# Spectral matmuls moved from the end of attention layer 0 to the routing stage, weight loads reordered, idle matmuls removed

## What was changed

The four `spectral` products leave the drain of layer 0 and stand after the first two routing matmuls and the transposes of layer 1's context, writing to `pt_ps`; their results go back into the buffers of the spectral weights. The 16 matmuls of the matrix stand behind the last expert tile. `w1` of tile t + 3 is loaded ahead of `b2` of tile t + 2, where it was loaded one turn later behind it. Both `keep_warm` calls are gone. The returned expert outputs land in the `w1` buffers.

```diff
-        y_all = wide[:, Y0:Y0 + NT * D].rearrange("p (b j d) -> p b j d", b=B, d=D)
+        y_all = w1_sb[:, 0:NT * D].rearrange("p (b j d) -> p b j d", b=B, d=D)
...
-        arT = xn_sb[:, :, :]
-        aiT = qT_sb[:, :, :, :].rearrange("p b c n -> p b (c n)")
+        arT, aiT = wfr, wfi
...
             load_b2(0, 0)
             load_b2(1, 1)
 
+            load_w1_tile(2, 0)
+
             def turn(t, parity):
-                load_w1_tile(t + 2, parity)
+                if not isinstance(t, int) or t + 3 < MT:
+                    load_w1_tile(t + 3, 1 - parity)
                 load_b2(t + 2, parity)
...
                 def step(j, k):
-                    if l == 0 and isinstance(j, int) and 0 <= 4 * j + k - UNITS - 3 < 2 * DC:
-                        spectral((4 * j + k - UNITS - 3) // DC, (4 * j + k - UNITS - 3) % DC)
...
+                        if l == 1 and isinstance(j, int) and 4 * j + k == LAG_T:
+                            pe.wait_ge(m_ready, 1)
...
             nc.tensor.matmul(o_ps[:, 1, P:2 * P], cst[:, C_ONE:C_ONE + P], rt[:, 2, :],
                              start=True, stop=True).then_inc(route_done, 1)
+            turn_context(1)
             pe.wait_ge(L[0]["pt_ev"], UNITS)
-            pe.wait_ge(ar_ev, 2)
-            for oc in range(DC):
-                n = 0
-                for w, f in ((arT, dft[0]), (aiT, dft[2])):
-                    ...
-            i.then_inc(m_done, 1)
-            prepare(1)
+            for part in range(2):
+                for oc in range(DC):
+                    spectral(part, oc)
+            project_keys(1)
             for t in range(NT):
...
             i.then_inc(route_done, 1)
+            pe.wait_ge(ar_ev, 2)
             prepare_values(1, 1)
-            pe.wait_ge(m_ready, 1)
             prepare_values(1, 0)
             pe.wait_ge(w2_in, 16 * NE)
             pe.wait_ge(L[1]["kbd_ready"], QH)
-
-            def keep_warm(n):
-                for i in range(n):
-                    nc.tensor.matmul(out_ps[:, 0:D], ident, cst[:, C_ID:C_ID + D], start=True, stop=True)
-
-            keep_warm(24)
...
             expert_turns(pe, turn)
             outputs(MT - 1, (MT - 1) % 2, expert(MT - 1))
-            keep_warm(24)
+            for oc in range(DC):
+                n = 0
+                for w, f in ((arT, dft[0]), (aiT, dft[2])):
+                    for ic in range(DC):
+                        i = nc.tensor.matmul(pt_ps[:, 0, oc * D:(oc + 1) * D], w[:, ic, oc * P:(oc + 1) * P],
+                                             f[:, ic, :], start=(n == 0), stop=(n == 2 * DC - 1))
+                        n += 1
+            i.then_inc(m_done, 1)
             attend(1)
```

More of the change, by code:

```diff
@@ L142, in flamingo_kernel @@
         w2_sb = wide[:, 0:NE * FC * D]
-        Y0 = NJ // 2 * PAIR - NT * D
-        y_all = wide[:, Y0:Y0 + NT * D].rearrange("p (b j d) -> p b j d", b=B, d=D)
+        y_all = w1_sb[:, 0:NT * D].rearrange("p (b j d) -> p b j d", b=B, d=D)
         NQ = HEADS // QH
@@ L411, in _, with turn_context @@
         def _(pe):
-            def prepare(l):
+            def turn_context(l):
                 s = L[l]
-                wk = wkT if l == 0 else wk1
                 pe.wait_ge(ctx_in if l == 0 else ctx1_in, 16)
-                if l == 1:
-                    pe.wait_ge(ar_ev, 2)
                 for c in range(DC):
@@ L424, in prepare, with project_keys @@
                 t.then_inc(s["ctx_T"], 1)
+            def project_keys(l):
+                s = L[l]
+                wk = wkT if l == 0 else wk1
                 pe.wait_ge(s["ctx_ev"], 1)
@@ L429, in prepare @@
                     pe.wait_ge(l1w_in, 16 * 2)
-                    pe.wait_ge(m_done, 1)
                 for oc in range(DC):
@@ L458, in spectral @@
                     for ic in range(DC):
-                        i = nc.tensor.matmul(score_ps[:, part, oc * D:(oc + 1) * D], w[:, ic, oc * P:(oc + 1) * P],
+                        i = nc.tensor.matmul(pt_ps[:, part, oc * D:(oc + 1) * D], w[:, ic, oc * P:(oc + 1) * P],
                                              f[:, ic, :], start=(n == 0), stop=(n == 2 * DC - 1))
@@ L610, in _ @@
             turn_weights(0, 2)
-            prepare(0)
+            turn_context(0)
+            project_keys(0)
             attend(0)
@@ L736, in step @@
                 def step(j, k):
[L737 to L740, removed]
                     if k % 2 == 0:
@@ L810, in _ @@
             attend(0)
-            act.wait_ge(m_done, 1)
-            nc.scalar.activation(m_sb[:, :, :].rearrange("p c n -> p (c n)"), pt_ps[:, 0, :], ACT.Copy,
-                                 scale=1.0 / D).then_inc(m_ready, 1)
             keep_context(1)
+            act.wait_ge(ar_done, 2 * DC)
+            copy(arT.rearrange("p b n -> p (b n)"), pt_ps[:, 0, :], ar_ev)
+            copy(aiT.rearrange("p b n -> p (b n)"), pt_ps[:, 1, :], ar_ev)
             def keep_xs(t):
@@ L843, in _ @@
             expert_turns(act, turn)
+            act.wait_ge(m_done, 1)
+            nc.scalar.activation(m_sb[:, :, :].rearrange("p c n -> p (c n)"), pt_ps[:, 0, :], ACT.Copy,
+                                 scale=1.0 / D).then_inc(m_ready, 1)
             attend(1)
@@ L952, in _ @@
                 pool.wait_ge(xn_stored[b], 16 * NJ)
-            pool.wait_ge(m_done, 1)
             for t in range(4):
```

## What the kernel has to compute

```python
x = x + tanh(g_xattn[0]) * L0_xattn(layernorm(x), ctx, ctx, bias, mask, ...)
x = x + tanh(g_ffn[0])   * L0_ffn(layernorm(x), gate_w, gate_b, expert_bias, w1, b1, w2, b2)
x = x + tanh(g_xattn[1]) * L1_xattn(layernorm(x), ctx, ctx, ...)
x = x + tanh(g_ffn[1])   * L1_ffn(layernorm(x), w_freq_real, w_freq_imag, bias)

def L0_ffn(x, ...):
    top_idx = argmax(x @ gate_w.T + gate_b + expert_bias)          # one of 8 experts
    for e in range(8):
        h = relu(x @ w1[e] + b1[e])                                # 256 -> 1024
        out += (top_idx == e) * (h @ w2[e] + b2[e])                # 1024 -> 256
def L1_ffn(x, w_freq_real, w_freq_imag, bias):
    y_freq = fft(x) @ complex(w_freq_real, w_freq_imag)
    return real(ifft(y_freq)) + bias
```

## Baseline

| what | value |
|---|---|
| median of 3 executions | 560.76 us (560.62 to 561.93) |
| profiled execution: its time, its span | 557.4 us, 555.6 us |
| busy TensorE matmul / VectorE / ScalarE / GpSimd | 495.3 / 296.1 / 202.2 / 219.7 us |
| mean granted TensorE clock | 0.975 of full speed |
| granted clock, 160 to 165, 165 to 170, 170 to 175 us | 0.51, 0.81, 1.00 |
| granted clock, 175 to 180, 180 to 185, 185 to 190 us | 0.72, 0.60, 1.00 |
| granted clock, 400 to 405, 405 to 415, 415 to 420 us | 0.75, 0.50, 0.89 |
| transfer of `w1` on the chain that ended last | 9% of the span |
| TensorE idle between 204 and 388 us until a `w1` load landed | 9.9 us, 8 times |
| VectorE ends layer 1's first two normalised tiles | 397.4 and 398.3 us |

### Profiler output for the unedited kernel

One profiled execution on the slowest core, in us unless ns is written; L12 is line 12 of the kernel. 1 busy time (PEld: TensorE's weight loads), 2 busy tenths in 40 slices (PEclk: granted clock), 3 DMA queues, 4 the chain that ended last, 5 costly groups with the idle time before them and its releaser, 6 DMA issues.

```text
span 555.6 us, 10857 instructions
## 1 busy us (share of the span) xinstructions
PE 495.3 (89%) x3357; PEld 437.7 (79%) x3358; DVE 296.1 (53%) x687; ACT 202.2 (36%) x485; POOL 219.7 (40%) x302
## 2 busy tenths in 40 slices
PE   1879999999997999988988999998879999999984
PEld 1757888888776889987888988897769888889873
DVE  0567998898633804411212111211378988898744
ACT  2125556556421112211211221120147756656631
POOL 4399989989510102322222222211321433333222
PEclk9999999999978899999999999999959999999999
DMA  7999505044151235546545545650400000000001
GB/s 196 275 320 298 163 21 171 9 128 137 52 165 62 76 124 181 172 164 203 189 153 178 203 151 176 196 185 34 160 1 0 2 21 16 13 19 20 10 21 38
DMA packets 50809, 65.34 MB, mean 118 GB/s; under 512 B 4926, under 2 KB 42298, under 8 KB 50778
## 3 DMA queue, kind: packets, MB, share of 16 engines
q1 hardware_dynamic: 44954, 56.09, 32.0%
q0 software_dynamic: 2416, 6.43, 3.6%
q10 hardware_dynamic: 3408, 2.44, 1.4%
HBM read 57.73 MB, written 7.21 MB: 117 GB/s over the span
## 4 chain that ended last, share of the span: by engine, by line
PE 63%; DMA 12%; DVE 9%; issue 5%; SPq 3%; POOL 3%; ACT 3%; DVEq 1%; ACTq 0%; POOLq 0%
PE o_ps L678 9%; DMA w_sb<-in_L_ffn_w_dram 9%; PE o_ps L577 9%; PE pt_ps L667 8%; PE in_ps L478 5%; PE pt_ps L545 5%; PE out_ps L563 5%; PE out_ps L645 4%; PE out_ps L555 3%; PE score_ps L667 3%; PE score_ps L521 3%; DMA wide<-in_fside_Bx16xSxS_dram 2%; PE score_ps L517 2%; PE out_ps L534 2%; PE score_ps L459 2%
## 5 line engine op out<-in xcount | busy, mean ns | idle before, releaser
L678 PE MATMUL o_ps<-wide,hT 128*128 x368 | 83.3, 379 | 0.8 <-DVE ys_sb L1311 0.8
L577 PEld LDWEIGHTS o_ps<-vblk,pt_sb 124*128 124x128 f32 x640 | 79.5, 193 | 1.5
L577 PE MATMUL o_ps<-vblk,pt_sb 124*128 124x51 f32 x640 | 78.4, 270 | 0.0
L678 PEld LDWEIGHTS o_ps<-wide,hT 128*128 128x128 f32 x368 | 68.1, 190 | 9.5 <-issue 1.2
L759 ACT ACTIVATE s_sb<-s_sb 128x616 f32<-128x616 f32 x64 | 45.9, 717 | 42.4 <-POOL s_sb L915 40.3
L850 POOL DMA_INDIRECT xn_sb<-normed_x,row_u x23 | 22.4, 974 | 87.2 <-PE in_ps L653 69.3
L856 POOL DMA_INDIRECT expert_y<-ys_sb,row_u x23 | 23.3, 1011 | 84.9 <-DVE ys_sb L1311 84.9
L703 ACT ACTIVATE pt_sb<-pt_ps 124x640 f32<-124x640 f32 x64 | 44.6, 697 | 23.2 <-PE pt_ps L545 22.9
L667 PEld LDWEIGHTS pt_ps<-xnT_sb,w_sb 128*128 128x128 f32 x352 | 40.1, 192 | 14.7 <-DMA w_sb<-in_L_ffn_w_dram 13.4
L667 PE MATMUL pt_ps<-xnT_sb,w_sb 128*128 128x128 f32 x352 | 42.2, 278 | 10.5 <-DMA w_sb<-in_L_ffn_w_dram 9.9
L545 PE MATMUL pt_ps<-cst,s_sb 128*124 128x128 f32 x320 | 46.8, 278 | 1.8 <-ACT pt_sb L703 1.8
(11 more groups left out here) (168 smaller groups left out, 855.1 us busy)
## 6 DMA issues: line engine op xcount, KB each, us to landing
w_sb<-in_L_ffn_w_dram SPq DMA_DIRECT2D x23, 1024.0 KB, 6.2
wide<-in_fside_Bx16xSxS_dram SPq DMA_DIRECT2D x8, 1232.0 KB, 12.1
wide<-in_L_ffn_w_dram SPq DMA_DIRECT2D x8, 1024.0 KB, 7.0
wide<-expert_y SPq DMA_DIRECT2D x8, 256.0 KB, 3.9
out_dram<-x_sb SPq DMA_DIRECT2D x16, 128.0 KB, 1.9
b2t_sb<-in_L_ffn_b_dram SPq DMA_DIRECT2D x12, 128.0 KB, 2.9
b2s_sb<-in_L_ffn_b_dram SPq DMA_DIRECT2D x11, 128.0 KB, 2.9
x_sb<-in_x_dram SPq DMA_DIRECT2D x4, 256.0 KB, 8.9
```

What stands on the lines that cost most here:

```text
L577: t = nc.tensor.matmul(o_ps[:, b, at:at + WH * HV], pt_sb[0:TW, kv % 2, w * P:(w + 1) * P], vblk[0:TW, b, w, c, :, :].rearrange("p h e -> ...
L678: i = nc.tensor.matmul(o_ps[:, 0, 0:D], hT_sb[parity][:, f, :], w2_sb[:, bass.ds(e * (FC * D) + f * D, D)], start=(f == 0), stop=(f == FC ...
```

## Measured

The edit saved 4.3% of the run time.

The changed kernel takes 536.42 us (median of 4 executions, 533.24 to 541.73) against 560.69 us (4 executions, 554.85 to 561.93): the ratio is 0.957, with a 95% interval of 0.946 to 0.968. It is about 24 us faster. Ratios here leave out executions more than 1.5% above their kernel's fastest, medians do not.

A forecast was written before the change was run, and what follows sets the result against it. In each of three stages, something the change touches was taken to lie on the chain that ended last. Terms: -16 - 7 + 2 - 6 + 2.5 - 0.5 = -25 us, giving 535.8 us, range 530 to 544.

The forecast's parts named there:

- Experts, 16 us less: Expert stage: 17 us is mostly waiting for w1; issued ahead of b2 it should land in time, about -16 us.
- Drain of layer 0, 7 us less: Layer 0's drain: spectral products hold 9.5 us of the chain; without them the last tile's latency remains, -7 us.
- Routing, 2 us more: Routing stage: clock rises about 5 us after TensorE resumes, so last routing matmuls and first gather come some 2 us later.
- Idle matmuls before the experts, 6 us less, and 2 to 3 back: Before the experts: 10.4 us on the chain; removal gives about -6 us, less 2 to 3 us for half-clock first tiles.
- Idle matmuls after the experts, 0.5 us less: Behind the experts: they hold TensorE 1.6 us past VectorE's first ready tile, mostly returned at half clock, -0.5 us.
- The slow side: Experts: without filler the clock stays at half; four such tiles cost 29 us, giving 565 us; chance of slower 0.02.

## Looking back

### Why the prediction was right, and where a term was off

The forecast was 535.8 us, in a range of 530 to 544; 536.42 us was measured, and 533.67 us for the same kernel run again later. Two executions of the changed kernel were profiled, called first and second below, with spans of 539.9 and 531.9 us; the profiled execution before has 555.6 us. The main cause of the gain is that `w1` of the tile after next is loaded ahead of `b2`: with this edit alone the kernel took 542.2 us against 559.49, and with it alone put back in the changed kernel 551.74 us against 536.42. The idle matmuls alone are worth 3 us by the medians (556.44 us), the moved products alone nothing (559.68 us). The three parts by themselves, 17.3 + 3.1 - 0.2 us, make up 20 of the 24 us by the medians; by the ratios (0.965, 0.987 and 1.001 against 0.957) they make up 26 against 24. The traces are closer: up to layer 1's first score product, so without the unsteady end, the three save 15.9 + 5.9 + 2.2 = 23.9 us, and the changed kernel saves 20.7 us in one execution and 24.7 in the other.

- **Experts, 16 us less.** Right, with its mechanism: a load of `w1` was issued late because it stood behind `b2`. A load sat 5.8 us behind a free buffer because SyncE's queue stood at `b2`; it now sits 0.2 us behind it. The stage fell from 184.2 to 168.2 us with the load order alone, 16.0 us. In the changed kernel it fell by 13.8, since its first 32 matmuls lost 2.2 us to the clock. The Trainium skill (Trainium Kernel Development and Optimization, Best Practices) advises double buffering so that DMA and compute overlap; the trace bears that out with an addition, as both kernels have two `w1` buffers, and only the one whose queue reaches the load when the buffer comes free overlaps it in full.
- **Drain of layer 0, 7 us less.** The 9.5 us of spectral products did come off, but this term was too large and unsteady: routing began 3.2 us earlier in the first execution and 6.2 us in the second. The step that failed took the drain's remaining small matmuls at the speed they had beside the spectral ones. The clock falls late in the drain either way. In the three traces of kernels with the spectral matmuls there it came back: from 165 to 175 us TensorE was busy for 8.9 to 9.2 us and the clock was 0.90, 0.91 and 0.97. In the five without them TensorE waits between small products, busy for 5.9 to 6.3 us, and the clock was 0.50; the last products with `wo` took 1.92 us in the first execution where they took 0.97. Routing began at 178.6 to 179.4 us in the three and at 172.0 to 175.6 in the five, on average 4.9 us earlier. The spread of the five goes with the moment of the fall: where it came at 158 to 160 us, routing began at 174.4 to 175.6; where it came at 163 to 165 us, at 172.0 and 172.4.
- **Routing, 2 us more.** Right: from the first routing matmul to the first row index it took 11.1 us (178.62 to 189.73) and takes 13.2 (175.46 to 188.62; 12.7 in the second execution). The 32 spectral matmuls last 9.3 us on the chain, the first ones at half clock, and the last routing matmuls wait behind them.
- **Idle matmuls before the experts, 6 us less, and 2 to 3 back.** Right: from the row indices to the first hidden matmul it was 14.6 us and is 9.1, so 5.5 less (6.2 in the second execution), and the first hidden products took 6.0 us and not 3.8. That this is the clock is shown by 16 idle matmuls put into the wait: 3.84 us again.
- **Idle matmuls after the experts, 0.5 us less.** The stretch went from 15.0 to 14.8 us. Layer 1's first transposes start 9.0 us after the last output product instead of 10.4, and nearly all of that is lost at half clock.
- **What the sum left out.** Layer 1's attention took 153 to 157 us instead of 152, the difference lies in the last 42 matmul instructions: 20.9 us at a granted clock of 0.60 in one execution and 17.1 at 0.83 in the other, where the profiled execution before had 16.1 at 1.00. The change doesn't do this: the same stretch took 21.1 us in the kernel before without its idle matmuls, whose code of layer 1 is the old one, and 16.0 in the changed kernel with the old load order. By the traces the whole gain is 15.7 us in one execution and 23.7 in the other. The second follows the forecast stage by stage (drain -6.2, routing and idle matmuls -4.6 against -4, experts -13.7 against -13.5, behind them -0.2 against -0.5, layer 1 +1.0 against nothing); the first does not in the drain (-3.2) and in layer 1 (+5.0). That the median lies 0.6 us from the forecast is therefore partly luck: it varies by more than that between executions.
- **The slow side.** It supposed four expert tiles at half clock without idle matmuls, 29 us. Only the first tile was, and in part: the clock was 0.54 from 195 to 200 us, 0.77 to 205 and 1.00 from there to the end of the stage.

Not settled is how much the moved products give once the idle matmuls are gone. All of the change but the load order took 551.74 us, the idle matmuls' removal alone 556.44, which would leave 4.7 us to the move; but the intervals of their ratios to the kernel before, 0.976 to 0.991 and 0.982 to 0.993, overlap, and their traces say otherwise: the kernel with the move reaches layer 1's first score product at 401.1 us, the one without at 397.7. From the first routing matmul to the first hidden one it takes 22.3 us with the move and 18.0 without, 4.4 us more, where the drain gave 3.0 (routing at 175.6 us against 178.6).

### What to carry to other kernels

In a queue that works in program order, a prefetch starts when everything ahead of it has been let go, not when its buffer is free: compare the time at which the buffer comes free with that of the issue. Here a large load behind a small one, whose wait ended a product later, cost 16 us, with both buffers in place. Idle matmuls that outlast the wait that they cover lie on the critical path: without them the first hidden product came 7.7 us earlier here. Idle matmuls that end just before the work arrives kept the clock here: 3.3 us in the traces, though not resolved in the medians. Before a matmul group is taken out of a stretch of small products, look at the granted clock there: the stretch that is left can run slower, and here gave 3.0 to 6.6 us for the 9.5 us of matmuls taken out.

### What was not expected of the hardware

- The same kernel's profiled executions differ by 8 us (539.9 and 531.9 us): 3.1 us up to routing, 1.1 in the routing stage and 4.0 in layer 1. In the first and the last of these the granted clock differs: 0.50 against 0.71 from 160 to 170 us, and 0.60 against 0.83 over the last 42 matmul instructions. The expert stage, where TensorE hardly pauses, agrees to 0.1 us. The Trainium skill (TensorE: Matmul & The Clock Gate, What's actually happening) says that the number of matmuls that run at the low clock varies from run to run, since the window in which activity is watched runs free of the kernel; these traces agree in that one stretch of code ran at 0.60 and at 0.83.
- In layer 1's last 15 us before the change TensorE was busy for 8.4 us and kept the full clock; in the last 20 us after it TensorE was busy for 12.8 us and had 0.59. Part of those busy microseconds are themselves long for being at half clock, so busy time alone does not tell which side is the cause. Why the clock fell there in some executions and not in others stays open.
- The first gather landed 7.2 us after its issue in the changed kernel; the kernel before has a median of 5.0 for its first two gathers, and of 3.7 for its five from 186 to 215 us. Two `w1` tiles of 1 MB are loaded in the same time (DMA share 0.95 from 190 to 195 us). Where the gather went out with the first of these loads, in the kernel before without its idle matmuls (189.76 and 189.69 us), it took 5.7 us; where it went out 1.7 and 2.1 us behind it, in the second and the first execution of the changed kernel, 6.5 and 7.2. That the loads delay it fits this, but was not tried by itself.
